# Sums of 512 columns over two blocks, waits carried by instructions, half of layer 1 in one slot at the end, and gathers at even distances in an eight-core recommendation tower

## The chip, the cores and the metric

One Trainium2 chip, all 8 cores. Each core computes 256 of the 2048 rows of the batch and nothing is exchanged between them. The time is that of the slowest core in microseconds (us), the median of several executions.

## The reference

For each row, 40 embeddings of 32 numbers are read from 40 tables (1,000 to 125,000 rows each). For each of the 780 pairs of fields (i < j) a matrix of its own, 32 x 32, gives z = e_i W e_j. Then a tower of three layers:

```
e = stack([tbl_f[ids[:, f]] for f in range(40)], axis=1)      # 2048 x 40 x 32
z = einsum('bke,kef,bkf->bk', e[:, I], W, e[:, J])             # 780 pairs
h = concatenate([z, dense_ctx], axis=1)                        # 796
h = maximum(h @ W_top1 + b_top1, 0)                            # 512
h = maximum(h @ W_top2 + b_top2, 0)                            # 256
y = h @ W_top3                                                 # 1
```

All in fp32.

## The kernel before

The 40 fields stand in 10 groups of 4, so that a group's embeddings, transposed, fill 128 partitions and 256 columns (`emb[:, n, :]`). A group is made in one of two ways, told by a letter of KIND. **H** groups (five, small tables) are looked up by matmul: VectorE (L796) or ScalarE (L742 and L745) makes a one-hot of 1024 columns for each chunk of 128 table rows, and TensorE multiplies it with the chunk (L587). **G** groups (five, large tables) are gathered row by row: GpSimd issues eight indirect DMAs for each (L550), 40 in all, and TensorE turns the result by an identity matmul (L600). Between two gathers GpSimd clears a small tile, `pause` (L557), which does nothing but take time. From the 19th gather on, a gather also waits for a number of products (L549).

The 780 pairs are packed in 50 units, taken two at a time (25 pairs of units). For two units TensorE multiplies weights and embeddings in 8 matmuls into two of three slots of PSUM (`fill_two`, `tile`, L610; one fp32 matmul is two MATMUL instructions in the trace). VectorE multiplies each unit's 4 x 256 columns with the other embeddings (`product`, L810). TensorE then sums over the 32 dimensions of a field by selection matmuls of 32 output columns into the bank of z (`drain_units`, L651). A block of z takes 8 units; ScalarE copies it out (L748) and clears the bank (L753), and the next sums wait for that. There are seven blocks. Layer 1 takes each block in four matmuls (m = 0 to 3, L673) that accumulate in four places: m = 0 and 2 in the bank in which groups are turned, m = 1 beside z, m = 3 in a slot that is free at the end ("late"). Layers 2 and 3 (L690, L696) follow.

No engine decides its order at run time. A planner in Python (class `Plan`) holds a cost for each step in units of its own (FILL 2.5, DRAIN 2.35, MATMUL 1.0, PRODUCT 2.75 and so on), and writes one list, ORDERED; each engine walks it and takes its own steps. When a fill can be placed it is preferred; layer 1 matmuls fill gaps. Loads are issued on SyncE's queue in the order of `load_order`. `gather_pace` tells for gather j how many products must be done first: j - 17, at most the first unit that needs the group.

Of the kernel before, what the change touches and what calls it, by code (L numbers as in the profile page):

```python
# [11 lines left out]
ACT = mybir.ActivationFunctionType  # L12

CORES = 8
P = 128
FIELDS = 40
DIM = 32
PER = P // DIM
# [10 lines left out]
KIND = "HHHGHGGHGG"  # L29
# [120 lines left out]
PAUSE = 240  # L150


# [3 lines left out]
QUARTERS = (0, 2, 1, 3)  # L156

# [4 lines left out]
GATHER_BEHIND = 17  # L162
GATHER_FIRST, GATHER_EACH, GATHER_LANDS = 15, 3.45, 10
# [8 lines left out]
ONE_HOT, ONE_HOT_ACT, PRODUCT, COPY = 1.95, 4.8, 2.75, 1.1  # L172
# [30 lines left out]
class Plan:  # L203


    def __init__(self):
# [8 lines left out]
        self.gathers = []  # L215
# [38 lines left out]
    def gathered_at(self, i):  # L254

        for j in range(len(self.gathers), BT * PER * (i + 1)):
            time = self.gathers[-1] + GATHER_EACH if j else GATHER_FIRST
            pace = gather_pace(j)
            if pace > len(self.product_at):
                return math.inf  # L260
            if pace:
                time = max(time, self.product_at[pace - 1] + MATMUL_TO_OTHER)
            self.gathers.append(time)
        return self.gathers[BT * PER * (i + 1) - 1] + GATHER_LANDS
# [38 lines left out]
    def piece_ready(self, k, m):  # L303
# [4 lines left out]
        if m == 3:  # L308
# [5 lines left out]
        return max(ready, self.z_free if m == 1 else self.turn_free)  # L314
# [14 lines left out]
    def take(self, start, step):  # L329
# [28 lines left out]
        elif kind == "drain_units":  # L358
# [3 lines left out]
            if u + 2 in BLOCK_ENDS:  # L362
                self.order.append(("zout", u // SELS))
                self.z_at[u // SELS] = self.copied(COPY)
                self.z_free = self.copied(COPY) if u + 2 < UNITS else self.act
        else:
# [4 lines left out]
            while self.next_layer1()[0] <= self.pe:  # L371
# [4 lines left out]
                if m == 3 and ("late",) not in self.slots:  # L376
                    self.slot("late")
# [12 lines left out]


def gather_pace(j):

    first = next(u for u in range(UNITS) if last_group(u) >= COLD_AT[j // (BT * PER)])
    return max(0, min(first, j - GATHER_BEHIND))
# [16 lines left out]
assert [x[1] for x in ORDERED if x[0] == "zout"] == list(range(ZBLOCKS))  # L412
# [5 lines left out]
FIRST_OF_Z = [next(x for x in _layer1 if x[0] == k) for k in range(ZBLOCKS)]  # L418
FIRST_OF_QUARTER = [next(x for x in _layer1 if x[1] == m) for m in range(M1)]
# [9 lines left out]
GATHER_PACE = [gather_pace(j) for j in range(BT * PER * len(COLD_AT))]  # L429
# [489 lines left out]
```

## Time and profile before

| | |
|---|---|
| median of 3 runs | 136.47 us (135.16 to 137.05) |
| profiled execution | 134.4 us |
| its span (core 3, the slowest) | 132.8 us |
| spans of cores 0 to 3 | 128.8, 132.1, 129.9, 132.8 us |
| spans of cores 4 to 7 | 117.9, 118.0, 119.2, 117.0 us |
| TensorE, VectorE busy (core 3) | 114.3 us (86%), 83.2 us (63%) |
| ScalarE, GpSimd busy (core 3) | 47.9 us (36%), 55.6 us (42%) |
| 50 products (L810) | 58.9 us |
| 29 one-hots of VectorE (L796) | 23.3 us |
| read from HBM | 13.27 MB a core |

An engine's busy share is an average over stages: one-hots and lookups first (to about 27 us), then pairs of units while loads and gathers still run (to about 60), then pairs alone, then the tail of layers 1 to 3. PE is TensorE's matmul row, PEld its weight loads, DVE VectorE, ACT ScalarE, POOL GpSimd. "x16" counts instructions. Times in a timeline are from the span's start.

### The profile page before, as it was taken

To read this page: it belongs to the slowest core of one execution; us is meant where nothing else is said; L and a number is where in the kernel's file an instruction comes from. 1 tells how busy PE (TensorE), PEld (TensorE's weight loads), DVE (VectorE), ACT (ScalarE), POOL (GpSimd) and SP (SyncE) were. 2 spreads that over 40 slices of the span, in tenths; PEclk is the share of its full clock that TensorE was granted. 3 is DMA by queue.
4 is the path that set the end of the run, shared out by engine and by line. 5 is a ranking of instruction groups with operands and counts; after the bars stand their busy time and mean duration, and the time that the engine had idled before them with its cause. 6 is when DMAs were issued, how large, how long until landed. Compare 5 with 4: busy or idle time off the path is not lost.

```text
span 132.8 us, 3162 instructions; the slowest of 8 cores (117.0 to 132.8 us)
## 1 busy us (share of the span) xinstructions
PE 114.3 (86%) x1272; PEld 68.4 (51%) x1272; DVE 83.2 (63%) x82; ACT 47.9 (36%) x67; POOL 55.6 (42%) x84
## 2 busy tenths in 40 slices
PE   5959528889669846795999999999999999999993
PEld 4736305454146334453466556565555455558880
DVE  0087998833086498936648699888888888700110
ACT  4085089479990004866960420220200020020202
POOL 0699999998828373492777771000000000000000
PEclk9999999999999999998699999999999999999999
DMA  1799999999999830000010000000000000000000
GB/s 29 169 313 301 349 251 240 330 360 220 296 299 332 318 122 21 9 11 5 10 15 5 10 15 5 0 5 0 0 5 0 0 5 0 5 0 0 0 0 0
DMA packets 3919, 13.47 MB, mean 101 GB/s; under 512 B 1073, under 2 KB 1842, under 8 KB 3522
## 3 DMA queue, kind: packets, MB, share of 16 engines
q1 hardware_dynamic: 2624, 12.62, 30.9%
q0 software_dynamic: 1280, 0.66, 3.1%
q8 instruction: 10, 0.16, 0.5%
q14 instruction: 3, 0.02, 0.0%
q10 hardware_dynamic: 2, 0.00, 0.0%
HBM read 13.27 MB, written 0.00 MB: 100 GB/s over the span
## 4 chain that ended last, share of the span: by engine, by line
PE 54%; DMA 13%; DVE 12%; another core or an unknown queue 9%; issue 4%; SPq 4%; ACT 1%; DVEq 0%; ACTq 0%
PE t_ps L610 18%; PE z_bank L651 15%; DMA hot_idx<-hot_ids 13%; DVE prod L810 10%; PE turn_bank L673 6%; PE turn_bank L587 5%; PE z_bank L673 3%; PE t_ps L673 3%; PE t_ps L690 2%; DVE one_hots L796 2%; SPq L522 2%; SPq L524 1%; PE turn_bank L600 1%; PE t_ps L696 1%
## 5 line engine op out<-in xcount | busy, mean ns | idle before, releaser
L810 DVE TENSOR_TENSOR prod<-t_ps,emb 128x1024 f32<-128x1024 f32 x50 | 58.9, 1219 | 24.8 <-remote 12.3
L550 POOL DMA_INDIRECT gathered<-tbl,first x40 | 42.5, 1062 | 24.2 <-DVE prod L810 13.2
L610 PE MATMUL t_ps<-emb,w_sb 32*128 32x256 f32 (+1 forms) x400 | 32.9, 409 | 4.4 <-DVE prod L810 2.5
L651 PE MATMUL z_bank<-prod,consts_sb 128*32 128x256 f32 x400 | 29.7, 384 | 2.0 <-issue 1.3
L610 PEld LDWEIGHTS t_ps<-emb,w_sb 32*128 32x128 f32 (+1 forms) x400 | 21.9, 189 | 13.6 <-issue 12.8
L796 DVE TENSOR_SCALAR one_hots<-hot_idx,first 128x1024 f32<-128x1024 int32 x29 | 23.3, 868 | 7.3 <-DMA hot_idx<-hot_ids 6.8
L651 PEld LDWEIGHTS z_bank<-prod,consts_sb 128*32 128x32 f32 x400 | 12.4, 109 | 14.7 <-issue 9.9
L748 ACT COPY z<-z_bank 128x256 f32<-128x256 f32 x7 | 2.6, 372 | 45.0 <-PE z_bank L651 45.0
L742 ACT ACTIVATE one_hots<-hot_idx,first 128x1024 f32<-128x1024 int32 x15 | 17.1, 1140 | 4.0 <-DMA hot_idx<-hot_ids 4.0
L745 ACT ACTIVATE one_hots<-one_hots,first 128x1024 f32<-128x1024 f32 x15 | 17.3, 1151 | 1.4
L587 PE MATMUL t_ps<-one_hots,table 128*32 128x256 f32 x192 | 12.2, 381 | 6.1 <-ACT one_hots L745 3.1
L587 PE MATMUL turn_bank<-one_hots,table 128*32 128x256 f32 x160 | 13.8, 405 | 2.3 <-DVE one_hots L796 1.7
L557 POOL MEMSET pause<- 128x240 f32 x40 | 13.0, 326 | 0.0
L587 PEld LDWEIGHTS t_ps<-one_hots,table 128*32 128x32 f32 x192 | 6.9, 109 | 11.3 <-issue 9.2
L587 PEld LDWEIGHTS turn_bank<-one_hots,table 128*32 128x32 f32 x160 | 5.5, 115 | 9.6 <-issue 8.1
L673 PE MATMUL turn_bank<-z,w_sb 128*128 128x256 f32 x28 | 8.5, 409 | 0.0
L724 ACT COPY emb<-turn_bank 128x256 f32<-128x256 f32 x7 | 2.6, 373 | 12.6 <-PE turn_bank L600 5.4
L818 DVE TENSOR_SCALAR h<-z_bank,consts_sb 128x256 f32<-128x256 f32 x1 | 0.5, 484 | 10.2 <-PE z_bank L673 10.2
L673 PEld LDWEIGHTS turn_bank<-z,w_sb 128*128 128x128 f32 x28 | 4.7, 189 | 3.6 <-issue 3.3
L565 PE MATMUL z_bank<-blank 128*128 128x256 f32 x8 | 4.0, 650 | 1.6 <-DVE blank L822 1.6
L724 ACT COPY emb<-t_ps 128x256 f32<-128x256 f32 x3 | 1.1, 373 | 7.4 <-PE t_ps L587 7.4
L673 PE MATMUL z_bank<-z,w_sb 128*128 128x256 f32 x14 | 3.7, 394 | 0.0
(31 smaller groups left out, 44.7 us busy)
## 6 DMA issues: line engine op xcount, KB each, us to landing
hot_idx<-hot_ids SPq DMA_DIRECT2D x5, 512.0 KB, 5.5
w_sb<-w SPq DMA_DIRECT2D x1, 1792.0 KB
w_sb<-weights SPq DMA_DIRECT2D x1, 1664.0 KB
table<-hot_tables SPq DMA_DIRECT2D x3, 512.0 KB, 7.6
w_sb<-weights SPq DMA_DIRECT2D x1, 1536.0 KB
table<-hot_tables SPq DMA_DIRECT2D x2, 640.0 KB
w_sb<-weights SPq DMA_DIRECT2D x1, 896.0 KB
gathered<-tbl,first POOLq DMA_INDIRECT x40
```

The source lines that it names most:

```text
L550: nc.gpsimd.indirect_dma_start(gathered[:, i, t, DIM * q:DIM * (q + 1)], None, tables[ORDER[k]], bass.IndirectOffsetOnAxis(ap=idx[:, t, k: ...
L557: nc.gpsimd.memset(pause[:, :], 0.0).then_inc(paused, 1)
L565: nc.tensor.matmul(half, blank[:, 0:P], blank[:, :], start=True, stop=True)
L587: last = nc.tensor.matmul(into[DIM * q:DIM * (q + 1), :], table[:, col:col + DIM], one_hots[:, k % HOT_RING, q, :], start=(n < FIRST_GROUP ...
L610: return nc.tensor.matmul(t_ps[:, s % T_RING, j, :], w_sb[rows, col:col + P], emb[rows, f // PER, :], start=True, stop=True)
L651: last = nc.tensor.matmul(z_ps[DIM * j:DIM * (j + 1), :], sel[:, r, :], prod[:, (u + i) % PROD_RING, j, :], start=False, stop=(u + i + 1 i ...
L673: done = nc.tensor.matmul(h1_ps[m], *pair, start=(m == 3 and (k, m) == FIRST_OF_QUARTER[m]), stop=((k, m) == LAST_OF_QUARTER[m]), skip_gro ...
L724: done = nc.scalar.copy(emb[:, n, :], t_ps[:, n, 0, :] if n < FIRST_GROUPS else turn_ps)
L742: nc.scalar.activation(here, hot_idx[:, g, :], ACT.Abs, bias=row_number[:, c:c + 1], scale=-1.0).then_inc(act_distance, 1)
L745: nc.scalar.activation(here, here, ACT.Relu, bias=one, scale=-1.0).then_inc(act_hot_ready, 1)
L796: nc.vector.tensor_scalar(one_hots[:, k % HOT_RING, :, :].rearrange("p q b -> p (q b)"), hot_idx[:, g, :], row_number[:, c:c + 1], None, A ...
L810: done = nc.vector.tensor_tensor(result, first, second.broadcast_to([P, 2, 2, ROWS]), ALU.mult)
```

## The change

Seven edits go together.

- `z_place`: z is summed in rounds of 16 units into two blocks at once. One matmul of the sums takes 512 columns (two tiles of a unit), for each of four groups of 32 output columns, so two units take 4 matmuls instead of 8. The last two units are summed as before. ScalarE copies out and clears both blocks in one instruction each.
- Many separate waits become waits of the instruction that follows (`_wait_ge` on it): on TensorE the first matmul of a fill, of a lookup and of the sums; also on ScalarE, VectorE and GpSimd.
- Layer 1's m = 1 joins m = 3 in the late slot; neither starts before all units are filled, and both are handed to VectorE by one semaphore.
- The z bank no longer holds a part of layer 1.
- PAUSE goes from 240 to 480 elements.
- The gathers' pace: gather j waits for as many products as the planner has done by START + 4.2 j - 8 in its own units, at most the first unit that needs the group.
- KIND: group 6 is looked up and group 7 gathered, before the other way round.

The diff, its core:

```diff
-KIND = "HHHGHGGHGG"
+KIND = "HHHGHGHGGG"
...
+ROUND = 2 * P // (TILES * PER)
 SELS = P // (TILES * PER)
-BLOCK_STARTS = [*range(0, UNITS, SELS)]
+LAST = UNITS // ROUND * ROUND
+BLOCK_STARTS = [*range(0, UNITS, ROUND)]
 BLOCK_ENDS = [*BLOCK_STARTS[1:], UNITS]
-ZBLOCKS = len(BLOCK_STARTS)
+ZBLOCKS = 2 * (LAST // ROUND) + 1
...
-    return u // SELS, DIM * j + PER * (u % SELS)
+    if u >= LAST:
+        return ZBLOCKS - 1, DIM * j + PER * (u - LAST)
+    r = u % ROUND
+    return 2 * (u // ROUND) + j % 2, DIM * (2 * (r % 2) + j // 2) + PER * (r // 2)
...
-PAUSE = 240
+PAUSE = 480
...
+LATE = (1, 3)
...
-GATHER_BEHIND = 17
-GATHER_FIRST, GATHER_EACH, GATHER_LANDS = 15, 3.45, 10
+GATHER_EVERY, GATHER_BEHIND, GATHER_LANDS = 4.2, 8, 10
...
+        return START + GATHER_EVERY * (BT * PER * (i + 1) - 1) + GATHER_LANDS
...
-        if m == 3:
+        if m in LATE:
             if self.unit < UNITS:
                 return math.inf
...
-GATHER_PACE = [gather_pace(j) for j in range(BT * PER * len(COLD_AT))]
+
+GATHER_PACE = []
+for _j in range(BT * PER * len(COLD_AT)):
+    _time = START + GATHER_EVERY * _j - GATHER_BEHIND
+    _first = next(u for u in range(UNITS) if last_group(u) >= COLD_AT[_j // (BT * PER)])
+    GATHER_PACE.append(min(_first, len([t for t in PRODUCT_AT if t <= _time])))
...
-        z_ps, turn_ps = z_bank[:, 0, :], turn_bank[:, 0, :]
-        h1_ps = [turn_bank[:, 1, :], z_bank[:, 1, :], turn_bank[:, 0, :], t_ps[:, LATE_SLOT % T_RING, 0, :]]
+        turn_ps = turn_bank[:, 0, :]
+        h1_ps = [turn_bank[:, 1, :], t_ps[:, LATE_SLOT % T_RING, 0, :], turn_ps, t_ps[:, LATE_SLOT % T_RING, 1, :]]
...
+                        done = nc.gpsimd.memset(pause[:, :], 0.0)
                         if before:
-                            pool.wait_ge(paused, before)
-                        nc.gpsimd.memset(pause[:, :], 0.0).then_inc(paused, 1)
+                            done._wait_ge(paused, before)
+                        done.then_inc(paused, 1)
...
-                pe.wait_ge(dve_hot_ready if ONE_HOTS[k] == "dve" else act_hot_ready, ONE_HOTS_MADE[k])
...
+                    if q == 0:
+                        last._wait_ge(dve_hot_ready if ONE_HOTS[k] == "dve" else act_hot_ready, ONE_HOTS_MADE[k])
...
-                slot_free(s[1])
...
+                if u >= T_RING:
+
+                    first._wait_ge(p_ready, u + 2 - T_RING)
...
             def drain_units(u):
                 if u in BLOCK_STARTS and u:
-                    pe.wait_ge(z_free, u // SELS)
-                pe.wait_ge(p_ready, u + 2)
...
+                    pe.wait_ge(z_free, u // ROUND)
+                if u < LAST:
+                    r = u % ROUND // 2
+                    for c in range(4):
+                        last = nc.tensor.matmul(z_ps[DIM * c:DIM * (c + 1), :, :], sel[:, r, :],
+                                                prod[:, (u + c // 2) % PROD_RING, 2 * (c % 2):2 * (c % 2) + 2, :],
+                                                start=False, stop=(r == SELS - 1), skip_group_check=True)
+                        if c == 0:
+                            last._wait_ge(p_ready, u + 2)
...
+            def zout(i):
+                blocks = z_blocks(BLOCK_STARTS[i])
+                done = nc.scalar.copy(z[:, blocks[0]:blocks[-1] + 1, :], z_ps[:, 0:len(blocks), :])
+                done._wait_ge(drained, BLOCK_ENDS[i] // 2)
                 done.then_inc(z_out, 1)
...
+                if i + 1 < len(BLOCK_STARTS):
+                    done = nc.scalar.copy(z_ps[:, :, :], blank[:, :].unsqueeze(1).broadcast_to([P, 2, ROWS]))
+                    done._wait_ge(z_out, i + 1)
+                    done.then_inc(z_free, 1)
...
-                for m, ready in ((1, h1_second_ready), (3, h1_last_ready)):
+                for m in LATE:
                     done = nc.vector.tensor_scalar(h1[:, m, :], h1_ps[m], b1_sb[:, m:m + 1], 0.0, ALU.add, ALU.max)
-                    done._wait_ge(ready, 1)
+                    done._wait_ge(late_ready, 1)
                     done.then_inc(b1_ready, 1)
```

## Rows read from the trace of the kernel before

**Rows 1.** The cores: span and mean granted TensorE clock.

```profile
core 3: 132.8 us, clock 0.987
core 4: 117.9 us, clock 1.000
core 6: 119.2 us, clock 1.000
```

**Rows 2.** Timeline, VectorE, core 3: start, length, line, operands, count, [idle before, its releaser].

```profile
28.82 2.36 DVE L810 TENSOR_TENSOR prod<-t_ps,emb 128x1024 f32<-128x1024 f32 x2 [2.30 <-issue]
36.98 2.36 DVE L810 TENSOR_TENSOR prod<-t_ps,emb 128x1024 f32<-128x1024 f32 x2 [5.80 <-remote]
...
60.78 2.36 DVE L810 TENSOR_TENSOR prod<-t_ps,emb 128x1024 f32<-128x1024 f32 x2 [3.24 <-remote]
...
99.90 2.35 DVE L810 TENSOR_TENSOR prod<-t_ps,emb 128x1024 f32<-128x1024 f32 x2 [0.35 <-PE t_ps L610]
102.44 2.36 DVE L810 TENSOR_TENSOR prod<-t_ps,emb 128x1024 f32<-128x1024 f32 x2 [0.19 <-PE t_ps L610]
...
113.27 2.35 DVE L810 TENSOR_TENSOR prod<-t_ps,emb 128x1024 f32<-128x1024 f32 x2 [0.35 <-PE t_ps L610]
```

**Rows 3.** Timeline, VectorE, core 4.

```profile
8.15 18.09 DVE L796 TENSOR_SCALAR one_hots<-hot_idx,first 128x1024 f32<-128x1024 int32 x22 [6.69 <-DMA hot_idx<-hot_ids]
26.84 2.36 DVE L810 TENSOR_TENSOR prod<-t_ps,emb 128x1024 f32<-128x1024 f32 x2 [0.60 <-PE t_ps L610]
...
98.44 2.36 DVE L810 TENSOR_TENSOR prod<-t_ps,emb 128x1024 f32<-128x1024 f32 x2 [0.35 <-PE t_ps L610]
```

**Rows 4.** Waits, core 3: us in total, times, longest.

```profile
DVE prod L810 <- remote: 12.3, 3, 5.8
```

**Rows 5.** Timeline, GpSimd, core 3, four gathers: the first and the last.

```profile
54.64 0.95 POOL L550 DMA_INDIRECT gathered<-tbl,first  x1 [3.74 <-DVE prod L810]
...
58.92 0.95 POOL L550 DMA_INDIRECT gathered<-tbl,first  x1 [0.16 <-issue]
```

**Rows 6.** Timeline, GpSimd, core 0, six gathers: the first and the last.

```profile
66.90 1.30 POOL L550 DMA_INDIRECT gathered<-tbl,first  x1 [2.27 <-DVE prod L810]
...
75.09 0.95 POOL L550 DMA_INDIRECT gathered<-tbl,first  x1 [0.16 <-POOL pause L557]
```

**Rows 7.** Timeline, TensorE, lookups: one row of core 0, two of core 4.

```profile
62.07 4.26 PE L587 MATMUL turn_bank<-one_hots,table 128*32 128x256 f32 x40
...
53.34 2.37 PE L587 MATMUL turn_bank<-one_hots,table 128*32 128x256 f32 x40
55.52 1.05 PE L651 MATMUL z_bank<-prod,consts_sb 128*32 128x256 f32 x16
```

**Rows 8.** Timeline, TensorE, core 3; a step lasts until the next starts.

```profile
103.97 1.15 PE L610 MATMUL t_ps<-emb,w_sb 32*128 32x256 f32 x16
105.05 1.07 PE L651 MATMUL z_bank<-prod,consts_sb 128*32 128x256 f32 x16
106.05 0.70 PE L673 MATMUL turn_bank<-z,w_sb 128*128 128x256 f32 x2
106.68 1.15 PE L610 MATMUL t_ps<-emb,w_sb 32*128 32x256 f32 x16
...
123.42 2.32 PE L673 MATMUL z_bank<-z,w_sb 128*128 128x256 f32 x10
125.58 0.59 PE L673 MATMUL t_ps<-z,w_sb 128*128 128x256 f32 x2
```

**Rows 9.** One-hots, core 4 (ns min/median/max); GpSimd, core 3: one element, then 8 to 26 us.

```profile
L796 DVE TENSOR_SCALAR one_hots<-hot_idx,first x29: 732/807/1105, 8.2 to 55.7; 128x1024 f32<-128x1024 int32 x29
...
L850 POOL MEMSET const-float32-0.0<- 128x1 f32 x1 | 0.1, 98 | 0.5 <-issue 0.5
...
L557 POOL MEMSET pause<- 128x240 f32 x11 | 3.5, 315 | 0.0
```

**Rows 10.** ScalarE by line, core 3: busy us, mean ns, idle before.

```profile
L742 ACT ACTIVATE one_hots<-hot_idx,first 128x1024 f32<-128x1024 int32 x15 | 17.1, 1140 | 4.0 <-DMA hot_idx<-hot_ids 4.0
```

More of the change, by code:

```diff
@@ L254, in gathered_at @@
     def gathered_at(self, i):
[L256 to L264, printed above, removed]
+        return START + GATHER_EVERY * (BT * PER * (i + 1) - 1) + GATHER_LANDS
     def product(self, s):
@@ L375, in take @@
                 m = self.next_layer1()[2]
-                if m == 3 and ("late",) not in self.slots:
+                if m in LATE and ("late",) not in self.slots:
                     self.slot("late")
@@ L411 @@
 SLOT_OF = [SLOTS.index(what) for what in PRODUCTS]
-assert [x[1] for x in ORDERED if x[0] == "zout"] == list(range(ZBLOCKS))
+assert [x[1] for x in ORDERED if x[0] == "zout"] == list(range(len(BLOCK_STARTS)))
 assert [x[-1] for x in ORDERED if x[0] == "group_out"] == list(range(GROUPS))
@@ L654, in drain_units @@
[L654 to L662 removed]
+                    pe.wait_ge(z_free, u // ROUND)
[7 more added lines that the diff above has]
+                            last._wait_ge(p_ready, u + 2)
+                else:
+                    pe.wait_ge(p_ready, u + 2)
+                    for r in range(2):
+                        for j in range(TILES):
+                            last = nc.tensor.matmul(z_ps[DIM * j:DIM * (j + 1), 0, :], sel[:, r, :],
+                                                    prod[:, (u + r) % PROD_RING, j, :], start=False, stop=(r == 1),
+                                                    skip_group_check=True)
@@ L671, in layer1 @@
                     if (k, m) in FIRST_OF_Z:
-                        pe.wait_ge(z_out, k + 1)
-                done = nc.tensor.matmul(h1_ps[m], *pair, start=(m == 3 and (k, m) == FIRST_OF_QUARTER[m]),
+                        pe.wait_ge(z_out, FIRST_OF_Z.index((k, m)) + 1)
+                done = nc.tensor.matmul(h1_ps[m], *pair, start=((k, m) == FIRST_LATE),
                                         stop=((k, m) == LAST_OF_QUARTER[m]), skip_group_check=True)
@@ L713, in _ @@
                     drain_units(*a)
-                elif step == "zout":
-                    blocks_out += 1
                 elif step == "layer1":
-                    layer1(*a, groups_out, blocks_out)
+                    new = a[1] not in LATE and groups_out > max(groups_waited, FIRST_GROUPS)
+                    layer1(*a, groups_out - FIRST_GROUPS if new else 0)
+                    groups_waited = groups_out if new else groups_waited
                 elif step == "layers23":
```

89 lines of the change are left out of this document (39 added, 50 removed).

## Prediction

> **What bounds the kernel now.** I read the list of cores first [rows 1]. Core 4 runs for 117.9 us and core 6 for 119.2, core 3 for 132.8, with the same instructions; cores 0 to 3 lie near core 3, 4 to 7 near core 4. The kernel's time is that of the slowest core, so the first question is where core 3 loses what core 4 does not. VectorE's timeline answers it: the products (L810) mark progress, two to a pair, 25 pairs. On core 3 the first pair starts at 28.82 and the last at 113.27 [rows 2], on core 4 at 26.84 and 98.44 [rows 3]. Between these marks core 3 needs 84.45 us and core 4 71.60: **12.85 us are lost between first and last pair**, nothing after (132.8 - 113.27 and 117.9 - 98.44 are both 19.5 us). The lost time has a name in the waits: VectorE waits 12.3 us for "remote" in three places of core 3 [rows 4], one of 5.80 and one of 3.24 us in the timeline [rows 2]; core 4 has none. After about 62 us both cores step alike.
>
> The next view is GpSimd's timeline. Core 3's third long wait (57.54 to 60.78) lies over four gathers issued from 54.64 to 58.92, 1.43 us apart on average [rows 5]: 0.95 for the gather, 0.31 for the pausing memset [rows 9], the rest between them. On core 0 six gathers from 66.90 to 75.09, 1.64 us apart on average [rows 6], bring no such wait. A burst at 1.43 us precedes each long wait that I looked at on cores 0 to 3, and TensorE itself is served slowly there: 40 lookup instructions take 4.26 us on core 0 inside such a burst, 2.37 on core 4 [rows 7]. So I read the loss as something that gathers at 1.43 us fill up, on this die alone, and at 1.64 us do not. Why the die matters is not to be seen; DMA is nearly idle from 55 us on.
>
> The undisturbed step is TensorE's: fill 1.07, sums 1.00, one layer 1 matmul 0.63 us, together 2.71 from fill to fill [rows 8]. Where TensorE has less to do the pitch is 2.54 (99.90 to 102.44) [rows 2], which is VectorE's loop: two products of 2.36 and a gap of 0.19. Before the first pair VectorE bounds: on core 4 it makes 22 one-hots in 18.09 us without a gap [rows 3].
>
> **The change part by part**, against core 3's span of 132.8 us, 134.4 with what lies around it; the median of the runs, 136.47, is 2.1 above this execution.
>
> - *Gathers.* PAUSE doubles to 480 elements. A memset of one element takes 98 ns, one of 240 takes 315 [rows 9], so 480 should take about 315 + 217 = 530 ns, and the closest spacing goes from 1.43 to about 1.65 us, the spacing that was harmless on core 0. The new pace is laid out by the planner's clock, 4.2 of its units a gather. A pair costs it about 6.1 units (2.5 fill, 2.35 sums, 1.2 layer 1) and the chip 2.7 us, so 4.2 units are about 1.9 us. Bursts remain only where several gathers are released by one product, and then 1.65 us apart. Removed: between 0 and 12.85 us. I take 12.35, leaving 0.5 for a rest of one stall: **-12.35**. Lateness I cost at nothing: the last gather waits for about product 31 of 50, some 9 products before group 9 is needed, so about 12 us of cover; if that cover is gone, each late gather adds its 1.9 us to TensorE's turn.
> - *The longer memset beside the one-hots.* On core 4 a one-hot takes 732 ns at best, 1105 at worst [rows 9]; in GpSimd's timeline each long one has a memset in front of it. So a memset costs VectorE 373 ns here for 315 of its own, and 217 ns more should cost 217 more. Eleven memsets lie between 8 and 26 us [rows 9]; the new pace lets 13 gathers go before the first product, of which some 10 fall in this stretch. 10.5 x 0.217 = **+2.3 us** before the first pair, with nothing to hide it, since VectorE has no gap. Ends: 0 (gathers take the whole delay) and 10.5 x 0.373 = 3.9 (the cost doubles whole). The Trainium skill, page "SBUF — State Buffer", section "Who interferes with whom", says that tensor_scalar in a two-port mode and a GpSimd instruction exclude each other for the whole instruction, which speaks against this edit; by that rule, the trace agrees with its 1105 against 732 ns. The later batch of six one-hots (four extra on the fifth hot group) meets two memsets: **+0.3** (0 to 0.7).
> - *Sums of 512 columns.* Eight products' columns go through 4 matmuls instead of 8, but the columns streamed are the same. The sums take 1.00 us for 16 instructions [rows 8], 62 ns each; lookups of the same shape, run in one piece, start 40 instructions in 2.18 us (53.34 to 55.52) [rows 7], 54.5 each, or 0.87 for 16. The other 0.13 is the change of array shape, once a step, which stays. I take **0**, ends 0 and -0.13 x 24 = -3.1 us, of which VectorE's floor of 2.54 lets through at most 0.17 a pair. The Trainium skill, page "TensorE: Matmul & The Clock Gate", section "Wait — 56ns, not 53.3ns?", has a sequencer cost of about 62 ns for each MATMUL where decoding is done in software. By that rule halving the instructions would leave the array's time alone as the bound; the trace's 54.5 ns speaks against it here, and what it would give is a rival below.
> - *z out in pairs of blocks.* Seven copies and six clears of 256 columns become 3 and 3 of 512 and one of 256; ScalarE's 1024 columns take 1140 ns [rows 10], so 512 need about 630. z is free 1.3 us after a round ends; TensorE has a fill (1.07) and a layer 1 matmul (0.63) to do first. **0**, with up to 0.3 x 2 if nothing is placed there.
> - *Half of layer 1 at the end.* Before, 12 of 32 layer 1 matmuls stand between the pairs and 20 after the last fill. The half that may still go between (m of 0 and 2, blocks 0 to 3 and the dense part) is at most 10, and the m = 2 ones must wait for the last turn, so 9 or 10. Two or three more go to the tail, where TensorE is the bound and one costs 0.43 (ten instructions in 2.15) [rows 8]: 2.5 x 0.43 = **+1.1**. Each one missing in the middle gives back 2.71 - 2.54 = 0.17: **-0.4**. The late half is released to VectorE by one semaphore: 0.48 us for the first of its two outputs, while TensorE has two matmuls of layer 2 (0.86 us) to do before it needs it: 0.
> - *Waits inside instructions.* The separate wait stands ahead of matmuls whose semaphore is long set in the 2.71 steps: 0 there. In the some eight pairs of 2.54 us the loop product, wait, fill, product is the bound; ends 0 and -0.19 (the whole gap) each; I take a fifth of it: **-0.3**. On ScalarE and GpSimd, which aren't the bound, 0. On the matmul form the wait holds everything behind it on TensorE as the separate one did.
> - *Fifth hot group to place 6, a gathered one to place 7.* Ten chunk lookups (80 instructions) and a turn swap places; the instructions stay the same. Table 4 has landed by 39 us and its lookups come after 42. **0**, ends -0.5 and +1.
>
> Sum: -12.35 + 2.3 + 0.3 - 0.4 + 1.1 - 0.3 = -9.35, and 134.4 - 9.35 = **125.0 us**. For a check from core 6, the slowest undisturbed one: 119.2 + 3.0 + 1.6 = 123.8. All cores would end within some 4 us of each other.
>
> **The rivals.**
> - *The longest stall stays* (chance 0.15). It lies where the loads still run (31 to 37 us), and those aren't touched. For: it is the longest on core 3, 5.80 us. Against: the later ones, with DMA idle, have the same pattern. 125.0 + 5.8 = 131.
> - *The sums are bound by their instructions* (0.05, with the early stretch costing nothing another 0.05). 0.17 on some 13 pairs and 0.13 on the last three sums give 2.6 back: 122.4; without the memset's cost likewise 122.4.
> - *The stalls have nothing to do with gather spacing* (0.09). For: their cause is not seen, and gathers at 1.43 us do nothing on cores 4 to 7. Then only the costs stay: 134.4 + 3.0 = 137.4.
> - *Slower* (0.06): as before, and the lookups of the fifth hot group, moved up into the stretch of stalls, are served as on core 0: 4.26 instead of 2.37 us for 40 of 80 instructions, so +3.8 for 80, at 141.2 us. It decides as soon as a stall covers those lookups, from 42 us on; the place is L587 before pair 8.
> - My forecast: 0.60.
>
> About 2% (133.7 to 139.2) is what a measurement of this kernel can tell from no change. Faster: 0.60 + 0.15 + 0.10, less 0.02 for edges: 0.83. Same 0.11, slower 0.06. The range takes in the forecast with the ends of its costs (119.5: one-hots unharmed, sums shorter) and the rival at 131 with its costs at the upper end (134): **119.5 to 134**.
>
> **What would show it.** Right: spans of the two dies within 4 us; no "remote" wait of VectorE over 2 us; gathers never under 1.6 us apart; the 22 early one-hots in about 20.4 us and the first pair some 2.3 us later; sums of 8 instructions still 1.00 us apart from the next step; pitch 2.71 with a layer 1 matmul, 2.5 without; 22 or 23 layer 1 matmuls in the tail. Wrong: remote waits left on cores 0 to 3 in spite of the wider spacing, or TensorE waiting for a gather.

## The result

The changed kernel takes **123.55 us** (median of ten runs, 123.17 to 124.37); the kernel before, in ten runs beside it, 135.4 (133.0 to 137.05). The ratio is 0.912, with a 95% interval of 0.906 to 0.918: 8.8% faster. The prediction said 125.0, in a range of 119.5 to 134. Here and below the medians take in all executions, while the ratios leave out those counted as slow (one die longer than the other at a lower granted clock), which are most of those of the kernel before.

The profiled execution took 123.7 us, 122.1 of it the span of core 7. The list of cores comes first again, beside [rows 1]:

```profile
core 0: 120.5 us, clock 1.000
...
core 7: 122.1 us, clock 1.000
die 0 (median of its cores): 120.8 us, clock 1.000
die 1 (median of its cores): 121.0 us, clock 1.000
```

Before, the cores of the two dies lay 10 to 16 us apart; now all eight cores end within 1.6 us. The clock is not what held the long die: two of its cores were granted full speed throughout the profiled execution before, and were among the long ones all the same.

```profile
core 0: 128.8 us, clock 1.000
core 1: 132.1 us, clock 1.000
```

The timeline of VectorE on core 7, the slowest (columns as in [rows 2]):

```profile
8.06 20.79 DVE L808 TENSOR_SCALAR one_hots<-hot_idx,first 128x1024 f32<-128x1024 int32 x22 [6.59 <-DMA hot_idx<-hot_ids]
28.77 2.33 DVE L825 TENSOR_TENSOR prod<-t_ps,emb 128x1024 f32<-128x1024 f32 x2
...
38.59 5.93 DVE L808 TENSOR_SCALAR one_hots<-hot_idx,first 128x1024 f32<-128x1024 int32 x6
44.45 4.79 DVE L825 TENSOR_TENSOR prod<-t_ps,emb 128x1024 f32<-128x1024 f32 x4
...
59.40 4.81 DVE L825 TENSOR_TENSOR prod<-t_ps,emb 128x1024 f32<-128x1024 f32 x4 [4.29 <-PE t_ps L613]
...
67.10 2.36 DVE L825 TENSOR_TENSOR prod<-t_ps,emb 128x1024 f32<-128x1024 f32 x2 [0.33 <-PE t_ps L613]
...
72.52 14.65 DVE L825 TENSOR_TENSOR prod<-t_ps,emb 128x1024 f32<-128x1024 f32 x12 [0.36 <-PE t_ps L613]
...
100.82 2.36 DVE L825 TENSOR_TENSOR prod<-t_ps,emb 128x1024 f32<-128x1024 f32 x2 [0.35 <-PE t_ps L613]
```

Three marks cut a core's span: the start of the first pair of products, the start of the last, and the end. On core 3 before they are 28.82 and 113.27, with 19.5 us behind the last [rows 2]; on core 7 after 28.77, 100.82 and 21.3. So the 10.7 us between the two executions (134.4 and 123.7) are 0.05 before the first pair, **12.4 between first and last pair**, and 1.75 given back at the end. No product waits for "remote" any more, on any core; the 5.80 and 3.24 us of [rows 2] are gone. One wait of 4.29 us has appeared, on all eight cores at the same place. TensorE's timeline on core 7 shows what lies between the fill of the pair at 52.76 and the next fill:

```profile
51.58 1.15 PE L613 MATMUL t_ps<-emb,w_sb 32*128 32x256 f32 x16
...
56.80 0.64 PE L588 MATMUL turn_bank<-one_hots,table 128*32 128x256 f32 x8 [0.72 <-ACT one_hots L755]
...
58.22 1.15 PE L613 MATMUL t_ps<-emb,w_sb 32*128 32x256 f32 x16
```

From fill to fill it is 6.64 us: the fill itself 1.07, the last four of the ten chunk lookups 1.8, three steps of sums 3.05, and 0.72 in which TensorE waits for a one-hot of ScalarE.

GpSimd's timeline of the same core, in place of [rows 5]:

```profile
54.63 0.95 POOL L551 DMA_INDIRECT gathered<-tbl,first  x1 [0.17 <-issue]
55.59 0.51 POOL L556 MEMSET pause<- 128x480 f32 x1
56.26 0.95 POOL L551 DMA_INDIRECT gathered<-tbl,first  x1 [0.17 <-issue]
...
57.89 0.95 POOL L551 DMA_INDIRECT gathered<-tbl,first  x1 [0.17 <-issue]
```

Gathers are now 1.63 us apart at the closest, where they were 1.43. During the early one-hots they are 1.88 apart, since a gather takes 1.20 us there. Of TensorE, same core, the middle (beside [rows 8]) and the tail:

```profile
65.92 1.15 PE L613 MATMUL t_ps<-emb,w_sb 32*128 32x256 f32 x16
67.00 1.06 PE L656 MATMUL z_ps<-prod,consts_sb 128*32 128x512 f32 x8
67.99 0.70 PE L685 MATMUL turn_bank<-z,w_sb 128*128 128x256 f32 x2
68.62 1.15 PE L613 MATMUL t_ps<-emb,w_sb 32*128 32x256 f32 x16
...
73.80 1.15 PE L613 MATMUL t_ps<-emb,w_sb 32*128 32x256 f32 x16 [0.32 <-DVE prod L825]
...
103.42 1.13 PE L685 MATMUL turn_bank<-z,w_sb 128*128 128x256 f32 x4
104.48 1.13 PE L685 MATMUL t_ps<-dense_sb 16*128 16x256 f32 x4
...
106.53 3.72 PE L685 MATMUL t_ps<-z,w_sb 128*128 128x256 f32 x16
```

The step of fill, sums and one layer 1 matmul is 2.70 us from fill to fill (65.92 to 68.62), as before, and the sums are 0.99 us of it (67.00 to 67.99) in 8 instructions, where [rows 8] has 1.00 in 16. From 72.52 on VectorE bounds: twelve products in one run of 14.65 us. Less the last pair's own 2.36 that is 12.29 for five steps, a pitch of 2.46, with TensorE waiting 0.32 us for VectorE at 73.80. Behind the last fill the rows of L685 hold 4, 4, 16, 8, 8, 4 and 4 instructions (three of the seven are shown), so 24 matmuls of layer 1.

### The profile page after: what moved, and what is told of

It is laid out like the page before. It is cut to its first block, busy times and chain, and to the rows that moved or that the text cites. A ratio compares the mean times of both kernels' runs of the same rounds, so it can differ in the third digit from the quotient of the medians.

```text
span 122.1 us, 2551 instructions; the slowest of 8 cores (120.5 to 122.1 us)
## 1 busy us (share of the span) xinstructions
PE 106.7 (87%) x1080; PEld 55.6 (46%) x1080; DVE 87.1 (71%) x82; ACT 46.9 (38%) x61; POOL 63.5 (52%) x84
## 4 chain that ended last, share of the span: by engine, by line
PE 54%; DVE 25%; ACT 10%; DMA 5%; issue 3%; SPq 0%; DVEq 0%
PE t_ps L613 19%; DVE one_hots L808 16%; PE z_ps L656 13%; DVE prod L825 9%; PE turn_bank L685 7%; PE t_ps L685 6%; DMA hot_idx<-hot_ids 5%; ACT one_hots L755 5%; ACT one_hots L751 4%; PE turn_bank L588 3%; PE t_ps L700 3%; PE turn_bank L603 2%; PE t_ps L706 1%; PE z_ps L665 1%; ACT h L776 0%
## 5 line engine op out<-in xcount | busy, mean ns | idle before, releaser
L808 DVE TENSOR_SCALAR one_hots<-hot_idx,first 128x1024 f32<-128x1024 int32 x29 | 27.5, 1017 | 6.6 <-DMA hot_idx<-hot_ids 6.6
L656 PE MATMUL z_ps<-prod,consts_sb 128*32 128x512 f32 x192 | 25.2, 600 | 0.0
L556 POOL MEMSET pause<- 128x480 f32 x40 | 21.9, 547 | 0.0
L761 ACT COPY z<-z_ps 128x512 f32<-128x512 f32 (+1 forms) x4 | 2.1, 533 | 30.5 <-PE z_ps L656 28.5
L588 PE MATMUL turn_bank<-one_hots,table 128*32 128x256 f32 x160 | 10.9, 385 | 1.1 <-ACT one_hots L755 0.7
L588 PEld LDWEIGHTS t_ps<-one_hots,table 128*32 128x32 f32 x192 | 4.6, 108 | 14.5 <-DVE one_hots L808 12.8
L833 DVE TENSOR_SCALAR h<-t_ps,consts_sb 128x256 f32<-128x256 f32 x2 | 0.9, 480 | 12.3 <-PE t_ps L685 12.3
L685 PE MATMUL turn_bank<-z,w_sb 128*128 128x256 f32 x28 | 8.2, 405 | 0.0
L656 PEld LDWEIGHTS z_ps<-prod,consts_sb 128*32 128x32 f32 x192 | 4.7, 108 | 6.8 <-DVE prod L825 4.4
L685 PEld LDWEIGHTS turn_bank<-z,w_sb 128*128 128x128 f32 x28 | 4.7, 189 | 6.2 <-issue 5.9
L685 PE MATMUL t_ps<-z,w_sb 128*128 128x256 f32 x28 | 6.6, 383 | 0.0
L685 PEld LDWEIGHTS t_ps<-z,w_sb 128*128 128x128 f32 x28 | 5.2, 190 | 1.1 <-issue 0.4
L567 PE MATMUL z_ps<-blank 128*128 128x256 f32 x8 | 3.3, 556 | 1.6 <-DVE blank L837 1.6
```

Of the source, the lines that this page charges most:

```text
L556: done = nc.gpsimd.memset(pause[:, :], 0.0)
L567: nc.tensor.matmul(half, blank[:, 0:P], blank[:, :], start=True, stop=True)
L588: last = nc.tensor.matmul(into[DIM * q:DIM * (q + 1), :], table[:, col:col + DIM], one_hots[:, k % HOT_RING, q, :], start=(n < FIRST_GROUP ...
L656: last = nc.tensor.matmul(z_ps[DIM * c:DIM * (c + 1), :, :], sel[:, r, :], prod[:, (u + c // 2) % PROD_RING, 2 * (c % 2):2 * (c % 2) + 2, ...
L685: done = nc.tensor.matmul(h1_ps[m], *pair, start=((k, m) == FIRST_LATE), stop=((k, m) == LAST_OF_QUARTER[m]), skip_group_check=True)
L808: done = nc.vector.tensor_scalar(one_hots[:, k % HOT_RING, :, :].rearrange("p q b -> p (q b)"), hot_idx[:, g, :], row_number[:, c:c + 1], ...
```

## The experiments

**Theory A**, that of the prediction: gathers closer than some interval are what holds up one die, so either the longer pause or the new release times take the stalls away; the rest of the change moves a microsecond here and there. **Rival B**: the stalls are broken by the new order of work (fewer TensorE instructions, groups swapped), and the spacing is incidental. **Rival C**: the 512-column sums pay by themselves. All runs are timed beside the kernel before. Marks are given as "first pair, middle (first to last pair), tail".

Which die is the long one turned out to belong to the chip: cores 0 to 3 for e1 to e4 and for e9 to e11, cores 4 to 7 for e5 to e8, whose kernels ran together on another chip.

**e1: the kernel before with the longer pause alone.**

```diff
-PAUSE = 240
+PAUSE = 480
```

> The kernel before with the pausing memset of 480 elements instead of 240, and nothing else of the change. Theory (spacing: gathers less than about 1.6 us apart stall TensorE and the semaphores on cores 0 to 3): the closest gathers are 1.65 us apart, no wait of VectorE for remote above 2 us, the first pair 2 to 2.5 us later than before (about 29), spans of cores 0 to 3 near those of 4 to 7, all at 120 to 123 us, time 122 to 125. Rival (density: it is the number of TensorE instructions and waits, 3162 against 2551 records, that fills the same path): the stalls stay, cores 0 to 3 at 129 to 133 plus 2, time 135 to 139.

Measured: 127.65 us (126.93 to 128.08), beside 134.5 for before, ratio 0.953 (0.941 to 0.965): a gain, but not the 122 to 125 expected. The middle is 73.1 to 75.8 us on seven cores and 78.6 on core 1, against 82.6 to 85.9 on the long die before. The first pair starts at 27.5 to 28.3 and the tail is 19.5. Core 1 keeps three small stalls, of 1.71, 2.05 and 1.70 us, though its gathers are nowhere under 1.62 us apart. It has nine and then ten of them in a row at 1.63, where the changed kernel never has more than five:

```profile
35.53 2.36 DVE L810 TENSOR_TENSOR prod<-t_ps,emb 128x1024 f32<-128x1024 f32 x2 [1.71 <-remote]
```

And something new is in the way on cores 0, 4 and 6. TensorE's timeline on core 0:

```profile
74.52 0.68 PE L600 MATMUL turn_bank<-consts_sb,gathered 128*128 128x128 f32 x4 [1.98 <-DMA gathered<-tbl,first]
```

The last gather is late: GpSimd issues it at 72.08, the turn waits for it, and VectorE then waits 3.77 us. So the pause alone brings 6.9 us of the 11.9, and the late gather is one of the reasons why it stops there. In the changed kernel the last gather goes later still (75.7 to 77.3) and nothing waits for it, since its planner reckons with the slower pace and places the turn later.

**e2: the changed kernel with the old pause.**

```diff
-PAUSE = 480
+PAUSE = 240
```

> The changed kernel with the memset of 240 elements again; the new pace of the gathers stays. Theory that the pace alone is enough: no stalls, the 22 early one-hots in 18 to 18.5 us instead of 20.8, first pair at 26.5, time 2.0 to 2.5 us under the changed kernel, 121 to 121.5. Rival (the pause is what does it): gathers released by one product come 1.43 us apart in runs of three and more on cores 0 to 3, at least one stall of 3 us, cores 0 to 3 at 122 to 127, time 124 to 129, while cores 4 to 7 still gain 2 us.

Measured: 123.84 us (123.29 to 125.05), ratio 0.927 (0.908 to 0.946), which can't be told from the changed kernel. The marks tell two effects that cancel. The first pair starts at 25.2 to 27.0, 1.5 us earlier on the mean of the cores. Each core of the long die has one stall for "remote" (2.5 to 2.9 us) and a middle of 74.0 to 74.9, and on three of them the wait of 4.29 has grown to 4.6 to 5.3 behind a second burst; the other die has neither, and 71.9. Core 0, GpSimd and VectorE:

```profile
40.98 0.95 POOL L551 DMA_INDIRECT gathered<-tbl,first  x1 [0.17 <-issue]
...
46.83 0.95 POOL L551 DMA_INDIRECT gathered<-tbl,first  x1 [0.17 <-issue]
```

```profile
48.40 2.36 DVE L825 TENSOR_TENSOR prod<-t_ps,emb 128x1024 f32<-128x1024 f32 x2 [2.64 <-remote]
```

Five gathers from 40.98 to 46.83, 1.43 to 1.55 us apart, and the stall behind them. With the pause undone the rest of the change still removes all but one of the three or four stalls to a core, and the pause removes the last. The release times are the part of that rest that spreads the gathers, and e3, e4 and e6 stay free of stalls without three of the others; but the release times were never tried alone in the kernel before, so that the credit is theirs is argued, not shown.

**e3: sums of 256 columns in the changed kernel.**

```diff
-for c in range(4):
-    last = nc.tensor.matmul(z_ps[DIM * c:DIM * (c + 1), :, :], sel[:, r, :],
+for h, c in ((h, c) for h in range(2) for c in range(4)):
+    last = nc.tensor.matmul(z_ps[DIM * c:DIM * (c + 1), h, :], sel[:, r, :],
```

> The changed kernel with each 512-column sum split into two of 256 columns (24 steps with 16 instructions again instead of 8), everything else as changed. Theory (the array's columns are the bound): the sums' step stays 1.00 us against 0.99, first to last pair 72.1 us as changed within 0.3, time within 0.5 us of the changed kernel. Rival A (62 ns an instruction): the step is at least 0.13 us longer, 24 steps give up to 3 us. Rival B (density of TensorE's instructions makes the stalls): cores 0 to 3 stall again, time up by 3 us or more.

Measured: 123.96 us (123.66 to 125.92), ratio 0.926 (0.910 to 0.942). On five cores the middle is 72.11 to 72.15, against 72.04 to 72.23 in the changed kernel; on cores 0, 1 and 5 it is 72.6 to 72.95, and no run tells why. No product waits for "remote". The step on core 4:

```profile
65.45 1.07 PE L656 MATMUL z_ps<-prod,consts_sb 128*32 128x256 f32 x16
66.45 0.70 PE L685 MATMUL turn_bank<-z,w_sb 128*128 128x256 f32 x2
```

Sixteen instructions, 1.00 us. Rival C falls, and with it the part of rival B that blames the number of TensorE's instructions: with the sums back at 16 instructions a step no stall returns.

**e4: the changed kernel with the old places of the fifth hot group and the gathered one.**

```diff
-KIND = "HHHGHGHGGG"
+KIND = "HHHGHGGHGG"
```

> The changed kernel with the old order of groups (group 6 gathered, group 7 looked up); the planner lays the rest out anew. Theory (the swap is neutral, same instructions): within 0.5 us of the changed kernel. Rival A (the swap costs: VectorE's wait of 4.3 us before the pair at 59.4 comes from the moved lookups): 1 to 3 us faster than changed. Rival B (the swap is needed, since the third gathered group comes too late at the new pace): TensorE waits for gathers before group 6, 1 to 5 us slower.

Measured: 125.02 us (124.89 to 125.34), ratio 0.936 (0.927 to 0.945). The middle is 73.0 us, 0.95 longer, the tail 21.05, 0.25 shorter. VectorE on core 4:

```profile
57.76 2.36 DVE L825 TENSOR_TENSOR prod<-t_ps,emb 128x1024 f32<-128x1024 f32 x2 [4.01 <-PE t_ps L613]
...
66.58 2.36 DVE L825 TENSOR_TENSOR prod<-t_ps,emb 128x1024 f32<-128x1024 f32 x2 [1.44 <-PE t_ps L613]
```

In place of one wait of 4.29 there are two, 4.01 and 1.44 us. TensorE's rows ahead of the first:

```profile
53.80 1.07 PE L656 MATMUL z_ps<-prod,consts_sb 128*32 128x512 f32 x8 [1.39 <-DVE prod L825]
54.80 0.71 PE L603 MATMUL turn_bank<-consts_sb,gathered 128*128 128x128 f32 x4
56.59 1.15 PE L613 MATMUL t_ps<-emb,w_sb 32*128 32x256 f32 x16 [1.08 <-ACT emb L734]
```

Here it is not lookups: no fill is placed before the gathered group 6 is turned (54.80) and copied by ScalarE, and TensorE stands idle twice meanwhile. The 1.44 comes behind four chunk lookups in a row (62.68 to 64.43). The swap is worth 0.95 us by the middle and 0.7 with the tail. It has nothing to do with stalls: no "remote" wait shows on any core, so rival B loses its best candidate.

**e5: the kernel before with the second half of layer 1 moved to the end as well.** The quarter m = 1 goes into the late slot beside m = 3 (11 layer 1 matmuls between the pairs and 21 in the tail, in place of 12 and 20).

```diff
-if m == 3:
+if m in (1, 3):
...
-h1_ps = [turn_bank[:, 1, :], z_bank[:, 1, :], turn_bank[:, 0, :], t_ps[:, LATE_SLOT % T_RING, 0, :]]
+h1_ps = [turn_bank[:, 1, :], t_ps[:, LATE_SLOT % T_RING, 0, :], turn_bank[:, 0, :], t_ps[:, LATE_SLOT % T_RING, 1, :]]
```

> The kernel before with m = 1 of layer 1 in the late slot beside m = 3 (the z bank's second half unused), nothing else; the planner then has 11 of 32 layer 1 matmuls between the fills and 21 after, against 12 and 20 before and 8 and 24 in the changed kernel. Theory (a matmul moved to the tail costs 0.43 us there, and the rest of the changed kernel's longer tail comes from z in rounds of 16 units and the late last turn): on cores 4 to 7 the tail after the last pair's start goes from 19.5 to 19.9, not to the 21.3 of the changed kernel; the middle is 0 to 0.2 us shorter than 71.6. Rival (the late slot itself and its one semaphore cost the 1.8 us): tail 21 or more.

Measured: 134.83 us (134.64 to 135.01, two runs), beside 134.47 for before. On the die without stalls the middle is 71.15 to 72.05, the tail 20.3 to 20.4: 0.9 longer for one matmul more, where the theory had 0.4. The TensorE timeline shows why. On core 0 behind the last fill:

```profile
102.26 0.70 PE L671 MATMUL turn_bank<-z,w_sb 128*128 128x256 f32 x2
102.89 0.69 PE L671 MATMUL t_ps<-dense_sb 16*128 16x256 f32 x2
103.52 0.70 PE L671 MATMUL t_ps<-z,w_sb 128*128 128x256 f32 x2
104.14 1.07 PE L651 MATMUL z_bank<-prod,consts_sb 128*32 128x256 f32 x16
```

Three matmuls of three kinds take 1.88 us; on core 4 of before the three at this place are all of one kind and take 1.50 (101.05 to 102.55). The first matmul after a change of operand shape costs 0.63 us and a following one 0.43. One matmul (0.43) and two changes (0.38) make 0.8 of the 0.9.

**e6: the changed kernel with its waits as instructions of their own** on TensorE, where it has them inside matmuls.

```diff
+pe.wait_ge(p_ready, u + 2)
...
-if c == 0:
-    last._wait_ge(p_ready, u + 2)
```

> The changed kernel with TensorE's waits ahead of the first matmul of a fill, a lookup and the sums written again as separate wait instructions. Theory (a small gain where VectorE's loop is the bound): the loop's pitch, 2.46 us a pair in the run of six pairs from 72.5 us, goes back to 2.54, the middle 0.5 to 0.8 us longer, time up by 0.5 to 1. Rival (the form is free, and the shorter pitch comes from elsewhere): no difference beyond 0.2 us in the middle.

Measured: 125.65 us (125.08 to 128.37). The middle is 72.9 to 73.1 on five cores (73.7 to 74.1 on the others), the tail 21.3. Where VectorE bounds, core 0 has a row for each pair in place of the single run of twelve products:

```profile
73.51 2.35 DVE L821 TENSOR_TENSOR prod<-t_ps,emb 128x1024 f32<-128x1024 f32 x2 [0.18 <-PE t_ps L612]
76.05 2.35 DVE L821 TENSOR_TENSOR prod<-t_ps,emb 128x1024 f32<-128x1024 f32 x2 [0.19 <-PE t_ps L612]
```

The pitch is 2.54 us, that of the kernel before [rows 2], and not 2.46. TensorE begins its fill 0.41 us after it ended, and 0.32 with the wait inside. Seven such steps lie behind the wait of 4.3 us, and the stretch from there to the last pair is 0.64 us longer (57.70 to 99.75, against 57.80 to 99.21), so 0.09 a step; the other 0.2 of the 0.85 lie ahead of it. The two kernels ran on different chips, but the pitch and the gap of 0.41 are read inside one execution.

**e7: the changed kernel with a pause of 240 for the first 13 gathers and 480 for the others.** These are the gathers that lie beside the early one-hots.

```diff
-done = nc.gpsimd.memset(pause[:, :], 0.0)
+done = nc.gpsimd.memset(pause[:, 0:PAUSE // 2 if before < 13 else PAUSE], 0.0)
```

> The changed kernel with the pausing memset at 240 elements for the first 13 gathers and 480 for the rest. Theory (the long pause is needed only where TensorE runs at full rate; early it delays VectorE's one-hots): the 22 early one-hots in 18.1 to 18.5 us instead of 20.8, first pair 1 to 2 us earlier on all cores, middle unchanged at 72.1, no stall on cores 0 to 3, time 122 to 122.7. Rival (gathers 1.68 us apart fill the path on cores 0 to 3 early, and the stall comes later): cores 0 to 3 keep or lose the gain in the middle, time 123.5 or more.

Measured: **122.39 us** (121.98 to 124.66), beside 134.47 for before. The first pair starts at 25.2 to 28.3 (mean 26.5, against 27.6), the middle is 72.05 to 72.5, the tail 21.3, and no product waits for "remote". It has the lowest median here; the microsecond by which it beats the changed kernel is one between medians from different chips, but the first pair, where the edit acts, has moved by the same.

**e8: e7 with the gathers laid out closer** (10 layer 1 matmuls in the middle, 22 in the tail).

```diff
-GATHER_EVERY, GATHER_BEHIND, GATHER_LANDS = 4.2, 8, 10
+GATHER_EVERY, GATHER_BEHIND, GATHER_LANDS = 4.0, 8, 6
```

> As e7, and the planner's distance of gathers 4.0 instead of 4.2 and landing time 6 instead of 10, so that the last turn is placed three pairs earlier and 10 layer 1 matmuls instead of 8 stand between the fills, 22 instead of 24 after. Theory (TensorE has idle gaps of 0.3 us a pair from 73 to 84 us that can take them): tail 20.4 instead of 21.3, middle as e7 or up to 0.3 longer, time 121 to 122. Rival (TensorE then waits for the gathers): a wait for gathered before a turn, middle 1 us or more longer, time not under e7's.

Measured: 122.96 us (122.35 to 123.7). The tail is 20.4 us, 0.9 shorter, as two matmuls at 0.43 want; but the first pair comes at 26.6 to 28.5 and the middle takes 72.2 to 73.2. What the tail gains is lost ahead of it, and the two kernels can't be told apart by their times.

**e9 and e10: the kernel before with a pause of 360 and of 120**, to see how the stalls follow the interval.

```diff
-PAUSE = 240
+PAUSE = 360
```

> The kernel before with the pausing memset at 360 elements: the closest gathers come about 1.54 us apart (0.95 + 0.43 + the rest). Theory A (a rate of gathers that one die cannot keep up with; 1.43 us apart leaves a stall of about 3 to 7 us behind each burst, 1.63 us apart in experiment e1 left 1.7 and 2.1 us on one core): the stalls of VectorE for 'remote' are of a size between, 1 to 4 us, one or two to a core of the long die; that die's stretch from first to last pair is 75 to 80 us against 82 to 86 before and 73 to 76 at 480; first pair at 27 to 28; time 129 to 131. Theory B (any pause beyond 240 elements breaks the stalls, as by a phase): as e1, 127.5, no stall over 2.5 us. Theory C (the size of the pause has nothing to do with it): stalls of 3 to 7 us as before, 134.

Measured: 135.33 us (134.99 to 135.68, two runs), beside 134.18 for before. Gathers are 1.53 us apart, and the long die stalls as ever, where theory A had 75 to 80 us and 129 to 131 in all: the middle is 82.4, 83.5, 75.7 and 86.7 us on cores 0 to 3, 71.1 to 72.2 on the others. VectorE's waits on core 3:

```profile
DVE prod L810 <- remote: 17.4, 5, 5.3
```

> The kernel before with the pausing memset at 120 elements: closest gathers about 1.32 us apart. Theory A (rate): the long die loses more than before, five or six stalls, or longer ones; first to last pair 88 to 95 us there, time 138 to 144; the other die, which showed no stall at 1.43, shows its first ones or stays at 71 to 72 us; first pair about 1.2 us earlier than before on it (11 memsets shorter by 0.11 us). Theory C (size of the pause has nothing to do with it): 133 to 134.

Measured: 135.63 us (135.4 to 136.28), same "before". Gathers are 1.33 us apart; the middle is 85.1 to 86.6 on cores 0 to 3, 70.5 to 71.6 on the others. Theory A expected 88 to 95 us there and 138 to 144 in all, and this does not come. Set the mean middle of the long die against that of the other die in the same execution:

| interval in bursts, kernel before | long die | other die | lost | cores of the long die |
|---|---|---|---|---|
| 1.33 us (e10) | 85.7 | 71.2 | 14.4 | 85.1 to 86.6 |
| 1.43 us (before) | 84.3 | 71.8 | 12.5 | 82.6 to 85.9 |
| 1.53 us (e9) | 82.1 | 71.5 | 10.6 | 75.7 to 86.7 |
| 1.63 us (e1) | 75.5 | 74.1 | 1.3 | 73.5 to 78.6 |

The loss falls by some 2 us for each tenth up to 1.53 and then by 9 in one tenth. So the interval decides, and most of the fall lies between 1.53 and 1.63; but it is no sharp edge, since core 2 of e9 (75.7) did better than core 1 of e1 (78.6), and each row is one execution. By e9 and e10 alone theory C (the pause has nothing to do with it) would stand as well; it is e1, and below e11, that speak against it.

Why the loss grows so little with shorter intervals can be seen on GpSimd: the stalled products release the next four gathers late, so that after each burst it stands idle. So the small growth does not speak against something that fills with each gather. On core 0 of e10:

```profile
58.83 0.95 POOL L550 DMA_INDIRECT gathered<-tbl,first  x1 [0.16 <-POOL pause L557]
...
62.73 0.95 POOL L550 DMA_INDIRECT gathered<-tbl,first  x1 [2.73 <-DVE prod L810]
```

**e11: the changed kernel with hardly a pause behind the first 13 gathers** (8 elements).

```diff
-done = nc.gpsimd.memset(pause[:, :], 0.0)
+done = nc.gpsimd.memset(pause[:, 0:8 if before < 13 else PAUSE], 0.0)
```

> The changed kernel, with the pausing memset of the first 13 gathers cut to 8 elements and 480 for the later ones. The cost of the memset beside the one-hots: 22 early one-hots took 20.79 us with 480, and with 240 in e7 the first pair came up to 2 us earlier; if VectorE pays for each memset its own length, the one-hots take about 16.5 us here and the first pair starts at 23.5 to 26 us, as far as the hot tables have landed by then (else VectorE waits for them and the gain stops at e7's 25 to 27). The first 13 gathers are then only held apart by their own 0.95 us and what VectorE leaves them: spacing about 1.15 to 1.3 us while the loads still run. Theory A (rate of gathers): the long die has a stall of 3 to 7 us near 25 to 37 us, and the time is 124 to 128, worse than e7's 122.4. Rival (gathers stall nothing as long as the stretch is bound by VectorE's one-hots): 121 to 122, the fastest.

Measured: 130.99 us (130.58 to 131.28). The two dies part again, and this time ahead of the first pair: it starts at 33.5 to 35.9 on cores 0 to 3, at 23.8 to 26.2 on cores 4 to 7. From there on both have the middle of 72.1 (core 5: 73.6). VectorE's early one-hots on core 1:

```profile
7.52 4.77 DVE L808 TENSOR_SCALAR one_hots<-hot_idx,first 128x1024 f32<-128x1024 int32 x7 [6.06 <-DMA hot_idx<-hot_ids]
...
19.54 0.77 DVE L808 TENSOR_SCALAR one_hots<-hot_idx,first 128x1024 f32<-128x1024 int32 x1 [4.42 <-remote]
23.25 9.54 DVE L808 TENSOR_SCALAR one_hots<-hot_idx,first 128x1024 f32<-128x1024 int32 x13 [2.94 <-remote]
```

The time is above the 124 to 128 that theory A gave and the loss comes earlier, from 12 us on, but this is the theory at its plainest: in one kernel, the stretch with gathers 1.23 to 1.8 us apart, most of them about 1.3, costs one die 9.6 us on the mean (first pair at 35.0, against 25.4), and the stretch with 1.63 nothing. The other die shows what the memset costs VectorE: 19 one-hots in 12.92 us on core 4, 680 ns from one to the next. Core 4 then waits 3.00 us for indices, and core 6, whose first pair comes at 23.8, waits 1.73, so the loads bound it there.

What VectorE calls "remote" is TensorE in trouble. Its weight loads on core 1 in that stretch, two of twelve such rows from 12.85 to 22.48:

```profile
13.59 0.11 PEld L588 LDWEIGHTS t_ps<-one_hots,table 128*32 128x32 f32 x1 [0.64 <-issue]
14.35 0.14 PEld L588 LDWEIGHTS t_ps<-one_hots,table 128*32 128x32 f32 x2 [0.65 <-issue]
```

TensorE does one or two weight loads, stands 0.6 us (1.3 in two rows) for nothing that the profile can name, and goes on. In a healthy stretch of the same core, from 9.89, it does 24 in 1.13 us without a gap. The stalls of the kernel before look the same. Core 3, ahead of the product at 36.98:

```profile
33.82 0.15 PEld L651 LDWEIGHTS z_bank<-prod,consts_sb 128*32 128x32 f32 x3 [0.61 <-issue]
34.60 0.11 PEld L651 LDWEIGHTS z_bank<-prod,consts_sb 128*32 128x32 f32 x1 [0.63 <-issue]
```

From 33.04 to 36.84 such rows start 0.73 to 0.78 us apart, with one to five loads each. In the stalls looked at in e9 (core 3), e10 (cores 0 and 2) and e11 the step is the same, 0.71 to 0.79 us or about twice that, whatever the interval of the gathers.

## Why the prediction came out

**The stalls** were the term that mattered, and it held: -12.35 said, and all of the 12.85 us between the dies is gone, with no wait for "remote" left of the 12.3. (The 12.40 between the two marks of core 3 is the net of all that acts there, for which the terms had -12.75.) e1, e2, e9, e10 and e11 show that it is the interval between gathers, with most of the effect between 1.53 and 1.63 us. Three things of that step it had wrong or did not have.

- "At 1.64 us do not" was read off six gathers of core 0 [rows 6] whose 1.64 is a mean: they start at 66.90, 68.68, 70.30, 71.73, 73.67 and 75.09, so 1.42 to 1.94 apart. That a steady 1.63 does no harm was not to be seen there, and by core 1 of e1 it isn't quite so. That 1.65 sufficed is in part luck.
- It gave the credit to both edits together. e1 and e2 part them: the pause alone leaves late gathers, and the rest of the change removes most stalls even at 1.43.
- "On this die alone" belongs to the chip, as e5 to e8 show with the other die.

**The long memset beside the one-hots** was said to cost 2.3 us ahead of the first pair. Its price was right: 22 one-hots take 20.2 to 20.8 us, where runs without a gap took 18.09 [rows 3] to 18.6, so +2.1. The Trainium skill, page "SBUF — State Buffer", section "Who interferes with whom", has a tensor_scalar in a two-port mode and a GpSimd instruction exclude each other for the whole instruction. The traces agree: a one-hot takes 680 ns on the mean beside memsets of 8 elements (e11, core 4), 822 beside 240 (18.09 us for 22) and 945 beside 480 (20.79 for 22). The step that failed is "with nothing to hide it, since VectorE has no gap". That was read off core 4; four of the eight cores of before have gaps of 0.2 to 0.9 us in this stretch, for indices or for TensorE, and the first pair then waited another 0.60 on core 4 and 2.30 on core 3 [rows 2, 3]. The longer one-hots fill those waits: in the changed kernel all eight cores run the 22 without a gap and the first pair follows at once. The first pair came 0.85 us later on the mean of all cores against cores 4 to 7 of before, and 0.05 earlier than core 3's.

**The later batch** was said to cost 0.3 and cost 0.4, though the batch itself grew by more. Core 4 of before:

```profile
37.11 4.72 DVE L796 TENSOR_SCALAR one_hots<-hot_idx,first 128x1024 f32<-128x1024 int32 x6
42.55 2.35 DVE L810 TENSOR_TENSOR prod<-t_ps,emb 128x1024 f32<-128x1024 f32 x2 [0.72 <-PE t_ps L610]
...
63.34 2.36 DVE L810 TENSOR_TENSOR prod<-t_ps,emb 128x1024 f32<-128x1024 f32 x2 [0.36 <-PE t_ps L610]
```

The six one-hots went from 4.72 to 5.93 us (38.59 on core 7), +1.2. The term took two memsets of a longer size; the new release times also put more of them there (three gathers from 40.38 to 44.14 on core 7, and a pause of 0.95 at 39.26). But before, the next product waited 0.72 us for TensorE behind the batch, and now it waits for nothing, so the start of the batch and the next pair lie 5.44 and 5.86 us apart, +0.4. It came near by two errors that cancel.

**Sums of 512 columns**: 0 said, 0 measured (0.99 and 1.00 us; e3): halving the instructions at the same columns gains nothing, and the rival at 122.4 came near the measured time for reasons that were not its own.

**Half of layer 1 at the end**: +1.1 said, +1.75 measured. The price of 0.43 us a matmul was right, the count was not: 24 stand in the tail and 8 between the pairs, where the prediction had 22 or 23 and 9 or 10. Four more at 0.43 make 1.72. e5 adds that each change of operand shape costs 0.2 us more, which an orderly tail like this one hardly pays.

**Waits inside instructions**: -0.3 said, -0.9 by e6. 0.09 us of each gap of 0.19 was to be had, not 0.04; at the eight pairs counted that is 0.7.

**The swapped groups**: 0 said with ends of -0.5 and +1; by e4 -0.95 in the middle and -0.7 with the tail, outside those ends. Equal instructions are not equal waits: where the lookups and the turn stand decides whether VectorE has products to do meanwhile.

So the middle of an undisturbed core went from 71.60 to 72.05, where the terms had -0.4. The rows of core 4 of before and core 7 of after cut it in three. From the first pair to the fifth, behind the batch, nothing changed (26.84 to 42.55, 15.71; 28.77 to 44.45, 15.68). From the fifth to the twelfth the changed kernel is 1.86 us longer (42.55 to 63.34; 44.45 to 67.10): here lie the lookups of the fifth hot group and the wait of 4.29. From the twelfth to the last it is 1.38 shorter (63.34 to 98.44; 67.10 to 100.82), about what four layer 1 matmuls fewer at 0.17 and the waits inside instructions should give. What the prediction lacked is the 1.86: the new order of turns, lookups and sums between the fills, priced at 0. e4 shows only that the old order of groups would be worse in the changed kernel; no run isolates the rest.

In the sum the errors cancel in part: 2.35 too much ahead of the first pair on core 3, 0.65 too little in the tail, 0.35 too little in the middle give 125.0 for 123.7. The base was luck as well: the forecast was taken off one execution at 134.4, where the ten runs have a median of 135.4. The gain was 9.4 by the forecast, 10.7 between the profiled executions and 11.9 between the medians.

**z out in pairs**: no wait of TensorE for it shows, as said; a copy of 512 columns takes 586 ns (said: 630).

Two things stay open. What the gathers take from TensorE is not seen: its pauses of 0.6 us are put down to "issue", the late stalls come with DMA nearly idle, and the packets on the instruction queue number ten on core 3 and on core 4 of before alike. The even step of about 0.75 us in the stalls is the one trace of it that was found. And no run tells what makes one die of a chip immune at 1.33 us.

## To carry to other kernels

When equal cores of one program end far apart, take the good ones as the target and look for what the bad ones wait for. Spacing out a side engine's transfers can cure such a loss, but the long pause belongs where it is needed and the short one beside work that it slows (e7). Price a term from all cores, since a stretch without a gap on one has gaps on others that will swallow the cost. And check that an interval said to be harmless is one, and not the mean of uneven ones.

## Of the hardware, unexpected

- Indirect gathers from GpSimd in bursts 1.33, 1.43 or 1.53 us apart made TensorE of one die issue one to five instructions and then stand 0.6 us, again and again, for up to 7.5 us at a time; 1.63 us apart left at most 2.1 us, on one core. The die is 0 to 3 on some chips and 4 to 7 on another, and the four cores of the other die never showed it (down to 1.23 us on the chip where that was run).
- A gather instruction that takes 0.95 us alone takes 1.20 beside VectorE's one-hots; a memset of 480 elements 0.51 us alone and up to 0.99.
- A semaphore wait as an instruction of its own on TensorE cost 0.09 us a step against one inside the matmul, where the semaphore is the bound.
